# A five-step gated graph network on one core: opening and closing of the kernel reordered, and part of the neighbours' term moved to TensorE

**Profile.** How to read it: one execution, slowest core, us unless ns; L and a number is a source line. 1 busy time by engine, 2 the same in 40 slices (tenths; PEclk the granted TensorE clock), 3 DMA queues, 4 the chain that set the end, 5 groups by cost and what they waited for, 6 DMA issues and landing times.

```text
span 1086.6 us, 13208 instructions
## 1 busy us (share of the span) xinstructions
PE 1066.1 (98%) x5431; PEld 526.0 (48%) x5431; DVE 661.1 (61%) x1003; ACT 381.6 (35%) x576; POOL 114.6 (11%) x107
## 2 busy tenths in 40 slices
PE   8799999999999999999999999999999999999997
PEld 6454444444444444444444454444444444444466
DVE  6898977687477228724732863373277337416687
ACT  4957323134232223322322333222233223223344
POOL 0319090000030000000000000000000000400000
PEclk9899999999999999999999999999999999999999
DMA  9930000000000000000000000000000021000002
GB/s 337 356 122 1 1 1 1 1 1 1 1 1 1 1 1 1 1 1 1 1 1 1 1 1 1 1 1 1 1 1 1 1 81 41 1 1 1 1 1 79
DMA packets 9675, 28.24 MB, mean 26 GB/s; under 512 B 776, under 2 KB 4752, under 8 KB 7568
## 3 DMA queue, kind: packets, MB, share of 16 engines
q1 hardware_dynamic: 9616, 27.40, 7.0%
HBM read 25.30 MB, written 2.10 MB: 25 GB/s over the span
## 4 chain that ended last, share of the span: by engine, by line
PE 91%; DVE 4%; ACT 2%; SPq 1%; DMA 1%; issue 1%; DVEq 0%; ACTq 0%
PE psum L1726 40%; PE psum L1708 36%; PE psum L1619 10%; PE psum L1811 1%; DMA work<-adj_dram 1%; SPq L380 1%; PE psum L1864 1%; PE psum L1605 1%; DVE psum L1195 0%; PE psum L1851 0%; ACT Xv L500 0%; DVE psum L1194 0%; DVE stats L1308 0%; PE psum L2012 0%; DVE Xv L1527 0%
## 5 line engine op out<-in xcount | busy, mean ns | idle before, releaser
L1726 PE MATMUL psum<-work,W 128*128 128x512 f16 x2160 | 469.4, 379 | 0.0
L1726 PEld LDWEIGHTS psum<-work,W 128*128 128x128 f16 x2160 | 211.4, 98 | 253.2
L1708 PE MATMUL psum<-Xv,Lp 128*128 128x512 fp8e4 x896 | 197.0, 379 | 0.0
L1708 PE MATMUL psum<-Xu,Lp 128*128 128x512 fp8e4 x896 | 196.6, 379 | 0.0
L1708 PEld LDWEIGHTS psum<-Xu,Lp 128*128 128x128 f16 x896 | 87.7, 98 | 104.8
L1708 PEld LDWEIGHTS psum<-Xv,Lp 128*128 128x128 f16 x896 | 87.7, 98 | 103.5
L641 ACT ACTIVATE psum<-psum,biases,inv 128x512 f32<-128x512 f32 x80 | 60.0, 750 | 211.2 <-DVE psum L1195 211.2
L1178 DVE SCALAR_TENSOR_TENSOR work<-work,u_scale 128x512 f16<-128x512 f32 x48 | 36.4, 758 | 130.4 <-ACT work L618 130.4
L1194 DVE SCALAR_TENSOR_TENSOR psum<-work,c_gate,psum 128x512 f32<-128x512 f16 x120 | 89.8, 749 | 26.9 <-PE psum L1726 25.7
L465 POOL TENSOR_TENSOR work<-work 128x512 f32<-128x512 f32 x16 | 20.8, 1300 | 703.7 <-ACT work L587 703.7
L1195 DVE SCALAR_TENSOR_TENSOR psum<-work,c_gate,psum 128x512 f32<-128x512 f16 x120 | 90.7, 756 | 4.2
(11 more groups left out here) (180 smaller groups left out, 900.5 us busy)
## 6 DMA issues: line engine op xcount, KB each, us to landing
work<-adj_dram SPq DMA_DIRECT2D x16, 1024.0 KB, 7.2
Xv<-x_dram SPq DMA_DIRECT2D x8, 256.0 KB, 7.8
Xv<-x_dram SPq DMA_DIRECT2D x4, 512.0 KB, 8.4
out_dram<-Xv SPq DMA_DIRECT2D x8, 256.0 KB, 2.0
Xu<-L_gnn_r_W_dram SPq DMA_DIRECT2D x1, 768.0 KB, 6.9
Xu<-L_gnn_z_W_dram SPq DMA_DIRECT2D x1, 768.0 KB, 8.8
Xu<-L_gnn_h_W_dram SPq DMA_DIRECT2D x1, 768.0 KB, 10.3
Xu<-L_gnn_o_W_dram SPq DMA_DIRECT2D x2, 256.0 KB, 3.2
```

Of the source, the lines that this page charges most:

```text
L1708: last = mm(bank[SET_BANKS[d][b]], Lp[:, part, piece, i, :], moving(d, p, right, i), start=(fresh and i == 0 and part == HI), stop=(i == H ...
L1726: last = mm(b, W16[:, wp, q, k, m * P:(m + 1) * P], src, start=(first and i == 0 and j == 0), stop=(final and i == len(kts) - 1 and j == 2))
```

**Starting point.**

- time, median of 3 runs: 1087.52 us (1086.78 to 1089.47)
- the profiled execution: its time, its span: 1088.6 us, 1086.6 us
- TensorE busy: 1066.1 us (98% of the span)
- VectorE, ScalarE, GpSimd busy: 661.1, 381.6, 114.6 us
- chain of work that ended last: TensorE 91%, VectorE 4%, ScalarE 2%, DMA 1%
- TensorE's granted clock in 0 to 20, 20 to 40, 40 to 60 us: 1.00, 0.75, 0.99 of full
- TensorE busy in 20 to 40 us: 12.44 of 20 us
- TensorE's waits: three turnings of A for casts, one matmul of the last chunk for a split, one turning of h: 6.9, 1.0, 1.1 us
- ScalarE's copy of one finished block of two tiles at the end: 0.69 us
- bound of largest degree ready on VectorE, read by TensorE: 98.35, 100.15 us

**Task.**

```python
h = relu(layernorm(x))
state = h
for _ in range(5):
    s_in, s_out = state @ in_W.T + in_b, state @ out_W.T + out_b
    a_in, a_out = A @ s_in, A.T @ s_out
    a = concat(a_in, a_out, state)
    r, z = sigmoid(a @ r_W.T + r_b), sigmoid(a @ z_W.T + z_b)
    h_hat = tanh(concat(a_in, a_out, r * state) @ h_W.T + h_b)
    state = (1 - z) * state + z * h_hat
x = x + tanh(state @ o1_W.T + o1_b) @ o2_W.T + o2_b
h = relu(layernorm(x))
s = where(A.sum(1) > 0, A @ h[:, 0], 0)
x = x + relu(h @ w_self.T + s[:, None] * w_neigh.sum(1)[None, :])
```

**Modification.** In the opening, TensorE turns one tile of x and runs 56 matmuls on ones (`WARM_ON`) where it had turned the own weights and A's tiles 2 and 3. Groups 0 and 1 are computed in two halves of 256 columns; the first half needs A's tiles 0 and 1, and the own weights are turned between the halves. The points at which tiles are turned, degrees spread and bits of the fp8 combinations built are shifted to fit.

In the closing, the last chunk's insertions are rearranged: both `first_layer_hidden(0)` and `(1)` after its first gate, `first_layer_out(0)` and `(1)` after its second, the weights' row sums between its last two gates; the layernorm of the first eight tiles is computed inside the chunk. Behind it `sum_neighbours(0)` is cut into parts between other work. For the last four tiles (two blocks), `s` is turned to a row by a transpose, the row sums are laid into 4 x 256 columns of 16 partitions, each copy zero but for one row, and a further f32 matmul adds their product into the same bank as `own_term`; ScalarE applies the relu there, and VectorE only adds the residual.

```diff
+WARM_ON = 56
+ROW_TILES = 4
@@ TensorE: the opening
             turn_adj(0)
             turn_adj(1)
-            turn_own_w(0)
-            turn_adj(2)
-            turn_adj(3)
-            turn_own_w(1)
-            turn_own_w(2)
-            for g in range(12):
+            turn_x(0)
+            pe.wait_ge(biases_ready, 1)
+            for _ in range(WARM_ON):
+                mm(bank[0][:, 0:P], ones16[:, :], ones16[:, :], start=True, stop=True)
+            first_groups()
+            for g in range(2, 12):
                 whole_group0(g)
...
+            def first_groups():
+                for half in range(2):
+                    for g in range(2):
+                        pe.wait_ge(adj_t_ready, 2 if half == 0 else 4)
+                        if g == 1:
+                            pe.wait_ge(sigma_ready, 1)
+                        for i in range(32):
+                            if (g, 32 * half + i) in TURN_ADJ_AT:
+                                turn_adj(TURN_ADJ_AT[g, 32 * half + i])
+                            if i % 16 == 0:
+                                pe.wait_ge(first_split, ((1, 2), (3, 4))[g][i // 16])
+                            group0(g, i, half)
+                    if half == 0:
+                        for q in range(3):
+                            turn_own_w(q)
@@ VectorE: the opening
+            take_adj(0)
+            take_adj(1)
+            first_low(0)
+            first_low(2)
             dve.wait_ge(w_top_spread, 1)
...
-            take_adj(0)
-            first_low(0)
-            take_adj(1)
-            first_low(2)
+            first_state(0)
+            first_low(1)
+            first_low(3)
             take_adj(2)
             take_adj(3)
-            first_low(1)
-            first_low(3)
@@ where tiles are turned and degrees spread: (group, matmul)
-SPREAD_AT = {(8, 16): (0, 1), (9, 0): (2, 3), (9, 16): (4, 5), (10, 0): (6, 7)}
-DEG_TOP_AT = (7, 20)
+SPREAD_AT = {(8, 24): (0, 1), (9, 8): (2, 3), (9, 24): (4, 5), (10, 8): (6, 7)}
+DEG_TOP_AT = (8, 8)
@@ TensorE: the last chunk
-                    if final and n < 2:
-                        first_layer_hidden(n)
+                    if final and n == 0:
+                        first_layer_hidden(0)
+                        first_layer_hidden(1)
+                    elif final and n == 1:
+                        first_layer_out(0)
+                        first_layer_out(1)
...
-                if final:
-                    first_layer_out(0)
                 for m in range(FT):
                     gate_h_uv(K, m)
                     gate_h_rs(K, m)
+                    if final and m == 0:
+                        sum_weight_rows()
@@ ScalarE: the end of the last chunk
                 switch_on(K, 4)
+                if final:
+                    take_row_sums()
+                    hidden_on(2)
                 switch_on(K, 5)
@@ TensorE: the closing
             first_layer_hidden(2)
-            first_layer_out(1)
+            turn_h2(0)
             first_layer_out(2)
+            sum_neighbours(0, (0, 1))
             first_layer_hidden(3)
+            sum_neighbours(0, (2,))
             first_layer_out(3)
-            turn_h2(0)
...
             turn_h2(1)
-            pe.wait_ge(wsum_ready, 1)
-            sum_neighbours(0)
+            sum_neighbours(0, (3,))
             own_term(0)
+            sum_neighbours(1)
             turn_h2(2)
-            sum_neighbours(1)
             turn_h2(3)
-            for c in range(1, CHUNKS):
-                own_term(c)
+            own_term(1)
+            pe.wait_ge(h2t_split, 5)
+            pe.wait_ge(s_ready, 1)
+            nc.tensor.transpose(bank[1][0:TILES, 0:P], s_col[:, :], ident[:, :]).then_inc(s_turned, 1)
+            own_term(2)
+            own_term(3)
@@ TensorE: own_term
+                        if n >= TILES - ROW_TILES:
+                            pe.wait_ge(rows_ready, 1)
+                            pe.wait_ge(s_row_ready, 1)
+                            last = mm(bank[OWN_BANKS[b % 4]][:, i * D:(i + 1) * D], s_row,
+                                      rows_in[:, n - TILES + ROW_TILES, :], start=False, stop=True)
@@ VectorE: the closing
             add_neighbours(0)
             for b in range(2 * CHUNKS):
-                if b + 1 < 2 * CHUNKS:
+                rows = slice(2 * b, 2 * b + 2)
+                if 2 * b >= TILES - ROW_TILES:
+                    dve.wait_ge(self_parked, b + 1)
+                    nc.vector.tensor_tensor(x1[:, rows, :].rearrange(flat), h2[:, rows, :].rearrange(flat),
+                                            x1[:, rows, :].rearrange(flat), ALU.add).then_inc(out_ready, 1)
+                    continue
+                if 2 * b + 2 < TILES - ROW_TILES:
                     add_neighbours(b + 1)
```

More of the change, by code:

```diff
@@ L92 @@
 OWN_W_BANKS = [4, 2, 3]
[L93 to L94 removed]
+X_BANKS = [4, 2, 3, 2, 3, 2, 3, 2]
+WARM_ON = 56
+TH_BANKS = [(0, 1), (2, 3), (6, 7), (4, 5)]
 OUT_BANKS = [0, 1, 2, 3, 6, 7, 4, 5]
 OWN_BANKS = [6, 7, 4, 5]
[L97 removed]
+H2_BANKS = [(0, 1), (2, 0), (1, 2), (0, 3)]
+ROW_TILES = 4
 DEG_BANKS = [5, 6, 5, 6, 5, 6, 5, 6]
@@ L317, in gnn_kernel @@
         s_summed = sem("s_summed")
+        s_taken = sem("s_taken")
+        s_ready = sem("s_ready")
+        s_turned = sem("s_turned")
+        s_row_ready = sem("s_row_ready")
+        row_mask_ready = sem("row_mask_ready")
+        rows_ready = sem("rows_ready")
         self_summed = sem("self_summed")
@@ L703, in hidden_on, with take_row_sums, normalise @@
                                          scale=head_inv[:, O1:O1 + 1]).then_inc(th_ready, 1)
+            def take_row_sums():
+                act.wait_ge(wsum_summed, 1)
+                nc.scalar.activation(wsum_all, bank[3][:, 0:D], ACT.Copy).then_inc(wsum_ready, 1)
+            def normalise(c):
+                act.wait_ge(norm_ready, c // 2 + 1)
+                for j in range(4 * c, 4 * c + 4):
+                    ins = nc.scalar.activation(h2[:, j, :], x1[:, j, :], ACT.Relu, bias=shift[:, j:j + 1],
+                                               scale=rstd[:, j:j + 1])
+                ins.then_inc(h2_ready, 1)
             def chunk(K):
@@ L715, in chunk @@
                 if final:
-                    split_final(1)
                     hidden_on(0)
+                    hidden_on(1)
+                    split_final(2)
                 if first_half:
@@ L740, in chunk @@
                 switch_on(K, 2)
+                if K == HEADS_AT:
+                    split_final(1)
                 if first_half:
@@ L779, in _ @@
             cast(2)
+            first_left(1)
+            first_left(3)
             cast(3)
             park_combined(2)
-            first_left(1)
-            first_left(3)
             cast(4)
+            cast(5)
+            cast(6)
+            cast(7)
             own_weights(0)
-            cast(5)
             own_weights(1)
-            cast(6)
             own_weights(2)
-            cast(7)
             park_sum(0)
@@ L873, in _ @@
                     finish_left(t)
[L875 to L884, removed]
             def turned_h2(c):
@@ L897, in park, with place_rows, take_s_row @@
                                          bank[OWN_BANKS[b % 4]].rearrange("p (t d) -> p t d", d=D),
-                                         ACT.Copy, scale=head_inv[:, SELF:SELF + 1]).then_inc(self_parked, 1)
-            normalise(0)
+                                         ACT.Relu if 2 * b >= TILES - ROW_TILES else ACT.Copy,
+                                         scale=head_inv[:, SELF:SELF + 1]).then_inc(self_parked, 1)
+            def place_rows():
+                act.wait_ge(row_mask_ready, 1)
+                act.wait_ge(wsum_ready, 1)
+                act.wait_ge(o2_summed, 2 * CHUNKS)
+                for n in range(ROW_TILES):
+                    ins = nc.scalar.activation(rows_in[:, n, :], wsum_all[0:TILES, :], ACT.Copy,
+                                               scale=row_mask[:, n:n + 1])
+                ins.then_inc(rows_ready, 1)
+            def take_s_row():
+                act.wait_ge(s_turned, 1)
+                nc.scalar.activation(s_row, bank[1][0:TILES, 0:P], ACT.Copy, scale=HEAD_SCALE).then_inc(s_row_ready, 1)
+            split_final(CHUNKS - 1)
+            turned_h2(0)
             normalise(1)
-            turned_h2(0)
-            act.wait_ge(wsum_summed, 1)
-            nc.scalar.activation(wsum_all, bank[3][:, 0:D], ACT.Copy).then_inc(wsum_ready, 1)
+            hidden_on(3)
             turned_h2(1)
+            place_rows()
             normalise(2)
@@ L910, in _ @@
             turned_h2(3)
-            for c in range(1, CHUNKS):
-                park(c)
+            park(1)
+            take_s_row()
+            park(2)
+            park(3)
         @block.vector
@@ L1062, in _ @@
             take_adj(4)
+            take_adj(5)
+            take_adj(6)
+            take_adj(7)
             low_own(0)
-            take_adj(5)
```

(116 more changed lines are left out.)

56 lines of the change are left out of this document (23 added, 33 removed).

**Estimate beforehand.** TensorE was taken to bound the kernel, running almost without a gap from group 0's start to 1080.96 us. The opening's 3.5 us and the closing's 0.5 made 4.0 us gained: 1083.5 us, range 1081.0 to 1085.8.

**Effect.** The edit hardly moved the run time (-0.17%).

| | before | with the change |
|---|---|---|
| median of 20 runs each, side by side | 1088.60 us | 1086.67 us (1085.00 to 1087.74) |
| ratio, 95% interval | | 0.9983 [0.9976, 0.9989] |
| span of the profiled execution | 1086.6 us | 1085.2 us |
| first gate matmul | 132.37 us | 128.87 us |
| first output matmul of the last chunk | 1010.52 us | 1007.04 us |

A forecast was written before the change was run, and what follows sets the result against it.

The forecast's parts named there:

- The opening, forecast at 3.5 us: Start of the kernel: earlier group 0 and a kept-up clock, less moved work and narrower matmuls, were to net 3.5 us.
- an earlier start by 4.7 us: Opening: group 0's first half needs only tiles 0 and 1 and two splits, finished by about 32.6 us, 4.7 us earlier.
- 2.2 for the work moved behind it: Opening: turning tiles 2 and 3 and moving the own weights behind the start was to cost about 2.2 us.
- 1 for the narrower matmuls: Opening: 128 matmuls of 256 columns at 0.116 us, replacing 64 of twice that width, were to cost about 1 us.
- 1.7 for a clock kept up by matmuls on ones: Opening: ones were to keep the clock up where group 0's first matmuls had run at half, returning about 1.7 us.
- the stall that was ruled out: Opening: no stall was expected to eat the gain, as the degree bound has slack and its reader moves back.
- The closing, forecast at 0.5 us gained: Last chunk and what follows: fewer waits and less VectorE work, against a new wait and products, about 0.5 us gained.
- 3.0 us of waits removed: Closing: waits of 0.87 and 1.14 us and one of 1.0 in the last chunk were mostly to go.
- 1.7 put in: Closing: the second neighbours' sum was to wait for the second norms, costing about 1.7 us.
- 2.1 for the products: Closing: four f32 products, two records of 0.233 us each, and the turning were to add 2.1 us.
- 1.7 off VectorE: Kernel's end: VectorE, with one copy and one addition left, was to end about 1.4 us after TensorE, 1.7 less.
- The other way that the prediction named: Closing waits for last state and second norms grow 5 us, VectorE's deliveries hold the opening: 1089 us; no separate chance given.

**Why the prediction was wrong: a closing that was to gain and lost.**

**The main cause.** The new closing takes back more than half of what the new opening gives. In the traces the opening brings the first gates forward by 3.5 us and the closing is 2.1 us longer, which leaves 1.4; measured were 1.9. With the new opening alone the kernel took 2.9 us less than before (ratio 0.9973 [0.9962, 0.9984]), with the new closing alone 2.1 us more (ratio 1.0019 [1.0010, 1.0028]); their sum, 0.8 us less, is within these intervals of the measured 1.9. What makes the closing lose is that TensorE runs at half clock (1.2 GHz) behind the second neighbours' sum, on the chain that sets the end. With matmuls on ones in place of that sum the clock stayed at 1.00, and the trace was 2.7 us shorter from the first gates to the last addition.

**The opening, forecast at 3.5 us, came out in its total, in part by luck.** It was put as: an earlier start by 4.7 us, less 2.2 for the work moved behind it, with 0.4 back for the tile of x, and 1 for the narrower matmuls, plus 1.7 for a clock kept up by matmuls on ones; these terms make 3.6. The trace has group 0 start 5.2 us earlier, the first matmuls at a granted clock of 1.00 where they had 0.50, and the first gates 3.50 us earlier, a lead that was still 3.48 us in the last chunk. Two terms were off in its favour. The start was 0.5 us earlier than put, and the narrower matmuls cost 0.1 us and not 1: 128 of 256 columns at 0.109 us each (32 start to start in 3.49 us) take 14.0 us, 64 of 512 at 0.216 (14 in 3.03 us, in the trace of before) 13.9. Against them stands the stall that was ruled out, which came as one wait of 1.0 us for the parking of an early sum. The 1.7 us for the clock is what one execution of the old opening lost; in another, that of the kernel with the new closing alone, its first eight matmuls took 2.21 us and not 3.43, and the first gates started 1.4 us earlier. Against that execution the new opening gains 2.1 us, and the 2.9 that were measured for it alone lie between. The Trainium skill, "TensorE: Matmul & The Clock Gate", in "What's actually happening", says that the throttled clock is the default and that activity releases it; this case agrees, with 0.50 behind the idle stretch of before and 1.00 behind the ones.

**The closing, forecast at 0.5 us gained, was the step that failed.** Its four terms, 3.0 us of waits removed, 1.7 put in, 2.1 for the products and 1.7 off VectorE, add up to 0.9 us and not to 0.5; in the traces the closing lost 2.1.

- *Waits.* Forecast at 1.3 us gained on balance, they gave nothing. The old ones went; the new one, for the second norms, was 2.63 us, with 0.2 us of small ones beside it. TensorE resumed behind that wait 3.39 us earlier than before, no more than the opening gives by itself. The waits only changed place: work laid into the last chunk and in front of the last output matmuls pushed back the norms that hang on them (the hidden layer of the last chunk, with which that chain begins, starts 919.7 us behind the first gates, where it had started 916.9 us behind them). The other way that the prediction named, 5 us more of such waits, was right in kind and too large. With the wait filled by ones, or with the first neighbours' sum moved behind the last output matmuls, the kernel took what it took with the change (ratios 0.9983 and 0.9982). But in neither did the second sum start earlier (934.0 and 934.5 us behind the first gates, 934.0 with the change), so what an earlier sum would be worth no run shows.
- *The row products.* Forecast at 2.1 us with the turning of s, they take 2.9: 48 own matmuls and four products ran from 1073.32 to 1081.39 us, 8.07 us, where 48 own matmuls at the 2.62 us for 24 of an unthrottled execution make 5.2; the turning adds 0.1. They did take 1.7 us off VectorE, as forecast, and taking them out does not win the loss back: with VectorE adding the term again, TensorE ended 3.0 us earlier and the kernel still took 1087.23 us, no less than with the products.
- *The clock.* The forecast had no term for the clock in the closing. Behind the second neighbours' sum, 128 matmuls of two columns, the granted clock was 0.50 (1.2 GHz); the turnings of h took 3.52 us and the own term behind them 3.42, where with wide matmuls on ones in place of that sum (that half of the sum left out) they took 1.75 and 2.62 at a clock of 1.00. From the first gates to the last addition that kernel was 2.7 us shorter, more than the 2.1 us that the closing lost; its median was 3.2 us below the kernel before. The rows of before held the sign: 72 own matmuls behind the second sum took 9.67 us, where three times the 2.78 us of 24 make 8.3.

The half clock is not new: the kernel before had it behind its second sum as well. There it cost about 0.1 us, for VectorE's additions ran longer than TensorE and hid it: an execution of the old closing without the fall at this place ended 951.63 us behind the first gates, for 951.76. The change takes additions off VectorE, so that TensorE comes last; it also moves the turning of the third chunk's h behind the sum. Now the half clock lies on the chain that sets the end. With the clock up the closing would have gained about 0.6 us in the trace (2.7 less 2.1). That this is close to the forecast is luck: waits and products fell short by 1.4 and 0.8 us, and with the clock up 1.7 us that the half clock cost TensorE in the old closing (4.24 us for 2.62, 1.00 for 0.88) would be gone too.

Three things stay open. The medians put the worth of the clock nearer 1.2 us (3.16 below before, less the 1.93 of the change) than the 2.7 of the two profiled executions, and the intervals of the two ratios, [0.9964, 0.9983] and [0.9976, 0.9989], overlap. Of the eight executions with ones in place of the sum, five had a mean granted clock of 0.999 or 1.000 and took 1084.2 to 1085.1 us, and three had 0.998 and took 1086.0 to 1087.8 (the twenty of the change had 0.995 to 0.998); a half clock elsewhere in these three would explain the smaller median, but no trace shows it. Then, what it is in the sum that halves the clock, its two columns, its fp8 weights or its operands, no run separates. And the 0.8 us by which the kernel without the row products seems slower is not clear of its interval.

The absolute time was missed by 3.2 us: 1.1 of it is the kernel before, which measured 1088.60 us beside the change for 1087.52 in its first runs, and 2.1 the forecast's gain, 4.0 for 1.9.

**What to carry to other kernels.**

When work is taken off the engine that ends last, ask what the next engine in line has been hiding: its slow stretches, a half clock among them, become part of the time. Price TensorE's closing pieces at the clock that the rows behind similar work show, not at the best rate in the trace. And a gap that is filled from elsewhere may only change place: follow the chain that starts the next step (here output matmuls, norms, second sum) before counting a wait as gone.

**What the runs showed of the hardware.**

In this kernel TensorE was busy without a gap and still lost half its clock. In seven profiles a whole sum of 128 two-column matmuls (3.2 to 3.5 us) ran ten times, and eight times the granted clock was 0.50 in or behind it, once with matmuls on ones right in front of it; in the pieces of 32 and 64 such matmuls between wide ones, and behind 58 matmuls on ones in the sum's place, it stayed at 1.00. The sum itself does not suffer: its matmuls started 25 ns apart at a clock of 1.00 (3.22 us for 128, the second sum of before) and 26 where the clock fell in it (3.31 us, with the change). The Trainium skill, "TensorE: Matmul & The Clock Gate", in "Wait — 56ns, not 53.3ns?", states a floor of about 25 ns from start to start, however few the columns; the traces agree with their 25 and 26 ns.

An f32 product over 16 partitions and 256 columns between f16 matmuls cost about 0.71 us (2.83 us for four), where one over 128 partitions among its like took 0.47 (two records of 0.233); where the kind changed, the weight loads waited 0.21 and 0.33 us for their issue.
